# A layer-norm and adjacency product: neighbouring columns in two tiles, ends of chunks moved apart

### What does this kernel compute?

```python
h = jnp.maximum((x - mean(x)) / jnp.sqrt(var(x) + 1e-5), 0.0)   # row by row
x = x + (1.0 - 0.1) * (adj @ h) + 0.1 * L0_gnn_h
```

### What was edited?

A pair now takes 64 neighbouring columns per quadrant, the even ones in one tile and the odd ones in the other, with the rows of x dealt out alike, so a packet of x has two rows (1 KB). The order of windows mixes chunks 0 to 7, with ends three windows apart. The store and the residual loads are issued in halves by SyncE and ScalarE, the store one place earlier. The first window comes in three pieces, some of ScalarE's x loads are issued four places after the window before them, and the square root's function table is loaded ahead. Moments are handed on pair by pair. One of a chunk's nine plain pairs becomes a split pair of VectorE.

```diff
-    KINDS = ("PGGDGPGG" "PGGDGPGG" "PGGDGPPG" "PGGDGPGG")
+    PIECE = [range(0, 2), range(2, 4), range(4, 8)]
+    KINDS = ("PGGDGPGG" "PGGDGPGG" "PGGDGPDG" "PGGDGPGG")
...
     WINDOW = [(0, 0), (1, 0), (2, 0), (3, 0), (0, 1), (1, 1), (2, 1), (0, 2),
-              (1, 2), (2, 2), (0, 3), (3, 1), (1, 3), (3, 2), (2, 3), (3, 3)]
-    WINDOW += [(u, w) for u in range(4, CHUNKS) for w in range(WINDOWS)]
+              (1, 2), (2, 2), (0, 3), (3, 1), (3, 2), (1, 3), (4, 0), (4, 1),
+              (2, 3), (4, 2), (5, 0), (3, 3), (5, 1), (5, 2), (4, 3), (6, 0),
+              (6, 1), (5, 3), (6, 2), (7, 0), (6, 3), (7, 1), (7, 2), (7, 3)]
+    WINDOW += [(u, w) for u in range(8, CHUNKS) for w in range(WINDOWS)]
...
-    COPY_AFTER, BACK_AFTER, SUM_AFTER, WRITE_AFTER, STORE_AFTER = 5, 7, 11, 13, 15
+    COPY_AFTER, BACK_AFTER, SUM_AFTER, WRITE_AFTER, STORE_AFTER = 5, 7, 11, 13, 14
+    RESIDUAL_PLACE = [END[0] - WINDOWS * PAIRS] + [END[u] + STORE_AFTER for u in range(CHUNKS - 1)]
...
-    x_k = x.rearrange("(q t c) f -> q c t f", q=NQ, c=QUAD)
+    x_k = x.rearrange("(q g c t) f -> q c g t f", q=NQ, c=QUAD, t=T)
...
+        def store(eng, quadrants, u):
+            rows = slice(quadrants[0] * QUAD, (quadrants[-1] + 1) * QUAD)
+            eng.wait_ge(out_ready, u + 1)
+            eng.dma_start(out_m[u, rows], out_sb[rows, :].rearrange("p (s f) -> p s f", f=F)).then_inc(out_stored, 16)
+
+        def load_residual(eng, quadrants, u, to, of):
+            rows = slice(quadrants[0] * QUAD, (quadrants[-1] + 1) * QUAD)
+            if u > 0:
+                eng.wait_ge(out_ready, u)
+            eng.dma_start(to[rows, :].rearrange("p (s f) -> p s f", f=F), of[u, rows]).then_inc(res_loaded, 16)
...
-            load_x(act, half, 2)
-            load_first_piece(act, half, 1)
-            take_root(0)
-            for s in range(PLACES + COPY_AFTER + 1):
+            load_first_piece(act, half, 1)
+            act.wait_ge(const_ready, 1)
+            nc.scalar.activation(first_root[:, :], eps[:, :], ACT.Sqrt)
+            take_root(0)
+            load_x(act, half, 2)
+            load_first_piece(act, half, 2)
+            for s in range(PLACES + STORE_AFTER + 1):
                 if s == 2:
                     load_window(act, half, 1)
+                if s == 4:
                     load_x(act, half, X_AFTER_WINDOW[1])
-                if s == 6:
+                if s == 7:
                     load_window(act, half, 2)
...
-                        if v in X_AFTER_WINDOW:
-                            load_x(act, half, X_AFTER_WINDOW[v])
+                    if v in X_AFTER_WINDOW and s == (v - ADJ_RING + 1) * PAIRS + 4:
+                        load_x(act, half, X_AFTER_WINDOW[v])
...
-                    if s == (END[u - 1] + STORE_AFTER if u else END[0] - WINDOWS * PAIRS):
-                        load_residual(u)
+                    if s == END[u] + STORE_AFTER:
+                        store(act, half, u)
+                    if s == RESIDUAL_PLACE[u] + 1:
+                        load_residual(act, half, u, x_res, x_m)
+                    if s == RESIDUAL_PLACE[u] + 2:
+                        load_residual(act, half, u, h_res, h_m)
...
-                blocks = adj_sb[:, v % ADJ_RING, :, 2 * g * QUAD:2 * (g + 1) * QUAD]
+                group = 2 * g // T
+                blocks = adj_sb[:, v % ADJ_RING, :, group * T * QUAD:(group + 1) * T * QUAD]
+                blocks = blocks.rearrange("p j (c t) -> p t j c", t=T)[:, 2 * g % T:2 * g % T + 2]
...
                 nc.vector.transpose(to.rearrange("p t (j r) -> p t j r", r=QUAD),
-                                    blocks.rearrange("p j (t c) -> p t j c", c=QUAD)).then_inc(pair_turned, 1)
+                                    blocks).then_inc(pair_turned, 1)
```

More of the change, by code:

```diff
@@ L26, in gnn_layer_kernel @@
     BLOCKS = CHUNK // QUAD
+    T = 2
     W = 512
@@ L40, in gnn_layer_kernel @@
     VECTOR_LAG = 2
-    PIECES = 2
-    PW = W // PIECES
-    KINDS = ("PGGDGPGG" "PGGDGPGG" "PGGDGPPG" "PGGDGPGG")
+    PIECE = [range(0, 2), range(2, 4), range(4, 8)]
+    KINDS = ("PGGDGPGG" "PGGDGPGG" "PGGDGPDG" "PGGDGPGG")
     SPLIT_K = [k for k in range(CPAIRS) if KINDS[k] != "P"]
@@ L122, in gnn_layer_kernel @@
         eps = sb("eps", [P, 1])
-        stats = sb("stats", [P, MOST, 6])
+        first_root = sb("first_root", [P, 1])
+        stats = sb("stats", [P, 2, 2, 6])
         moments = sb("moments", [P, 2, MOST, 2])
@@ L139, in gnn_layer_kernel @@
         out_sb = acc_sb
-        first_piece_loaded = [sem(f"first_piece_loaded{b}") for b in range(PIECES)]
+        first_piece_loaded = [sem(f"first_piece_loaded{b}") for b in range(len(PIECE))]
         window_loaded = [sem(f"window_loaded{w}") for w in range(ADJ_RING)]
@@ L176, in load_first_piece @@
         def load_first_piece(eng, quadrants, b):
+            a, e = 2 * QUAD * PIECE[b][0], 2 * QUAD * (PIECE[b][-1] + 1)
             for q in quadrants:
-                eng.dma_start(adj_sb[q * QUAD:(q + 1) * QUAD, 0, :, b * PW:(b + 1) * PW],
-                              adj_v[0, q, 0, :, :, b * PW:(b + 1) * PW]).then_inc(first_piece_loaded[b], 16)
+                eng.dma_start(adj_sb[q * QUAD:(q + 1) * QUAD, 0, :, a:e],
+                              adj_v[0, q, 0, :, :, a:e]).then_inc(first_piece_loaded[b], 16)
         def load_x(eng, quadrants, lg):
@@ L183, in load_x @@
             for q in quadrants:
-                eng.dma_start(h_plain[q * QUAD:(q + 1) * QUAD, a:b, :, :].rearrange("p k t f -> p (k t) f"),
-                              x_k[q, :, 2 * a:2 * b, :]).then_inc(x_loaded[lg], 16)
+                eng.dma_start(h_plain[q * QUAD:(q + 1) * QUAD, a:b, :, :].rearrange("p (g k) t f -> p g (k t f)", k=T // 2),
+                              x_k[q, :, 2 * a // T:2 * b // T].rearrange("c g t f -> c g (t f)")).then_inc(x_loaded[lg], 16)
         def wait_window_free(eng, v):
@@ L213, in _ @@
             load_x(sp, half, 1)
+            load_first_piece(sp, half, 1)
             load_x(sp, half, 2)
-            load_first_piece(sp, half, 1)
+            load_first_piece(sp, half, 2)
             load_window(sp, half, 1)
@@ L225, in _ @@
                             load_x(sp, half, X_AFTER_WINDOW[v])
-                if s == END[0] - WINDOWS * PAIRS:
-                    load_residual(0)
                 for u in range(CHUNKS):
                     if s == END[u] + STORE_AFTER:
[L230 to L233, removed]
+                        store(sp, half, u)
+                    if s == RESIDUAL_PLACE[u]:
+                        load_residual(sp, half, u, x_res, x_m)
+                        load_residual(sp, half, u, h_res, h_m)
+            sp.wait_ge(out_stored, 32 * CHUNKS)
         @block.gpsimd
@@ L248, in layernorm_scales @@
                     pool.wait_ge(scales_ready, lg)
-                pool.wait_ge(moments_ready, lg + 1)
+                pool.wait_ge(moments_ready, GROUP[lg][-1] + 1)
                 nc.gpsimd.tensor_scalar(var_eps[:, :n], moments[:, i, :n, 1], EPS, 1.0, ALU.add, ALU.mult)
@@ L286, in take_root @@
                     act.wait_ge(const_ready, 2)
-                act.wait_ge(moments_ready, lg + 1)
+                act.wait_ge(moments_ready, GROUP[lg][-1] + 1)
                 nc.scalar.activation(root[:, lg % 2, :tiles_of(lg)], moments[:, lg % 2, :tiles_of(lg), 1], ACT.Sqrt,
@@ L321, in copy_acc @@
                 if u > 0:
-                    act.wait_ge(out_stored, 16 * u)
+                    act.wait_ge(out_stored, 32 * u)
                 nc.scalar.copy(acc_sb[:, :], acc[:, u % ACC_RING, :]).then_inc(acc_copied, 1)
[L326 to L329, removed]
             half = (2, 3)
@@ L367, in moments_of_pair @@
                 lg = GROUP_OF[k]
-                t = 2 * (k - GROUP[lg][0])
                 dve.wait_ge(x_loaded[lg], LOADED)
+                if k >= 2:
+                    dve.wait_ge(moments_ready, k - 1)
                 if k == GROUP[lg][0] and lg >= 2:
@@ L373, in moments_of_pair @@
                 for i in range(2):
-                    last = nc.vector.bn_stats(stats[:, t + i, :], h_plain[:, k, i, :])
+                    last = nc.vector.bn_stats(stats[:, k % 2, i, :], h_plain[:, k, i, :])
                 last.then_inc(stats_ready, 1)
@@ L381, in gather_moments @@
                 for i in range(2):
-                    last = nc.vector.bn_aggr(moments[:, lg % 2, t + i, :], stats[:, t + i, :])
-                if k == GROUP[lg][-1]:
-                    last.then_inc(moments_ready, 1)
+                    last = nc.vector.bn_aggr(moments[:, lg % 2, t + i, :], stats[:, k % 2, i, :])
+                last.then_inc(moments_ready, 1)
             def layernorm_recip(lg):
@@ L400, in turn_pair @@
                 if v == 0:
-                    if g % (PAIRS // PIECES) == 0:
-                        dve.wait_ge(first_piece_loaded[g // (PAIRS // PIECES)], LOADED)
+                    for b in range(len(PIECE)):
+                        if g == PIECE[b][0]:
```

(3 more changed lines are left out.)

### Where does the old version spend its time?

The page is one execution under the profiler, slowest core; times in us unless marked ns, Lnnn a source line. Parts: engine busy times, 40 slices in busy tenths (PEclk is TensorE's granted clock), DMA queues, the critical chain, the costliest instruction groups (busy, mean ns, idle before and its releaser), DMA issues.

```text
span 862.4 us, 8272 instructions
## 1 busy us (share of the span) xinstructions
PE 787.8 (91%) x2848; PEld 535.7 (62%) x2848; DVE 702.8 (81%) x765; ACT 424.5 (49%) x478; POOL 727.5 (84%) x353
## 2 busy tenths in 40 slices
PE   2757999999975999999999999899998999999997
PEld 0434665676743676676767666566665767666665
DVE  4657999998972898998989878886987979788795
ACT  2535777554422454545545454553544545454453
POOL 2557999799864899898989889798888979888896
PEclk9678999999997999999999999999999999999999
DMA  9999999999999999999999999999999999999970
GB/s 274 333 334 320 279 317 331 363 369 338 358 359 225 313 353 357 376 364 371 366 348 373 327 353 333 374 336 342 349 339 366 320 364 359 344 358 352 369 236 12
DMA packets 152810, 285.75 MB, mean 331 GB/s; under 512 B 5313, under 2 KB 17601, under 8 KB 152769
## 3 DMA queue, kind: packets, MB, share of 16 engines
q1 hardware_dynamic: 77536, 144.71, 52.2%
q10 hardware_dynamic: 75232, 140.52, 49.8%
HBM read 281.02 MB, written 4.19 MB: 331 GB/s over the span
## 4 chain that ended last, share of the span: by engine, by line
PE 37%; DMA 34%; DVE 16%; issue 4%; ACT 3%; ACTq 3%; POOL 1%; SPq 0%; DVEq 0%; POOLq 0%
DMA adj_sb<-in_adj_dram 28%; PE acc L488 12%; PE acc L497 8%; PE acc L502 8%; PE acc L511 8%; DVE raw_t L422 8%; DMA out_dram<-acc_sb 4%; DVE plain_t L422 3%; ACTq L184 2%; ACT a_hi L317 2%; DVE a_lo L430 2%; DVE turned L422 1%; DMA x_res<-in_x_dram 1%; DMA h_plain<-in_x_dram 1%; POOL a_lo L265 1%
## 5 line engine op out<-in xcount | busy, mean ns | idle before, releaser
L265 POOL TENSOR_TENSOR a_lo<-raw_t,a_hi 128x1024 fp32r<-128x1024 f32 x304 | 718.1, 2400 | 113.7 <-ACT a_hi L317 113.5
L317 ACT CAST a_hi<-raw_t 128x1024 fp32r<-128x1024 f32 x304 | 317.8, 1050 | 330.2 <-DVE raw_t L422 298.1
L422 DVE STREAM_TRANSPOSE raw_t<-adj_sb 128x1024 f32<-128x1024 f32 x304 | 361.2, 1211 | 8.3 <-PE acc L511 7.5
L488 PE MATMUL acc<-plain_t,h_plain 128*128 128x512 f32 x576 | 275.1, 600 | 26.4 <-DVE plain_t L422 26.4
L497 PE MATMUL acc<-a_hi,h_hi 128*128 128x512 f32 x736 | 258.8, 433 | 40.5 <-ACT a_hi L317 40.1
L511 PE MATMUL acc<-a_lo,h_hi 128*128 128x512 f32 x736 | 262.8, 439 | 0.0
L422 DVE STREAM_TRANSPOSE plain_t<-adj_sb 128x1024 f32<-128x1024 f32 x144 | 175.9, 1221 | 80.4 <-DMA adj_sb<-in_adj_dram 59.5
L502 PE MATMUL acc<-a_hi,h_lo 128*128 128x512 f32 x736 | 232.5, 398 | 3.1 <-DVE h_lo L395 3.1
L497 PEld LDWEIGHTS acc<-a_hi,h_hi 128*128 128x128 f32 x736 | 136.9, 192 | 108.1 <-ACT a_hi L317 63.8
L511 PEld LDWEIGHTS acc<-a_lo,h_hi 128*128 128x128 f32 x736 | 140.3, 191 | 63.3 <-issue 38.1
L488 PEld LDWEIGHTS acc<-plain_t,h_plain 128*128 128x128 f32 x576 | 109.2, 191 | 111.3 <-issue 84.7
(11 more groups left out here) (21 smaller groups left out, 47.6 us busy)
## 6 DMA issues: line engine op xcount, KB each, us to landing
adj_sb<-in_adj_dram SPq DMA_DIRECT2D x126, 1024.0 KB, 16.0
adj_sb<-in_adj_dram ACTq DMA_DIRECT2D x126, 1024.0 KB, 18.9
h_res<-in_L_gnn_h_dram SPq DMA_DIRECT2D x16, 256.0 KB, 10.7
x_res<-in_x_dram ACTq DMA_DIRECT2D x16, 256.0 KB, 14.3
out_dram<-acc_sb SPq DMA_DIRECT2D x16, 256.0 KB, 17.1
adj_sb<-in_adj_dram SPq DMA_DIRECT2D x4, 512.0 KB, 10.3
adj_sb<-in_adj_dram ACTq DMA_DIRECT2D x4, 512.0 KB, 10.9
h_plain<-in_x_dram SPq DMA_DIRECT2D x6, 256.0 KB, 19.6
```

The costliest lines, as they stand in the source:

```text
L265: nc.gpsimd.tensor_tensor(a_lo[:, i % RAW_RING, :, :], raw_t[:, i % RAW_RING, :, :], a_hi[:, i % HIGH_RING, :, :].bitcast(fp32), ALU.subtr ...
L317: nc.scalar.copy(a_hi[:, i % HIGH_RING, :, :], raw).then_inc(a_hi_ready, 1)
L422: nc.vector.transpose(to.rearrange("p t (j r) -> p t j r", r=QUAD), blocks.rearrange("p j (t c) -> p t j c", c=QUAD)).then_inc(pair_turned, 1)
L488: last = nc.tensor.matmul(acc[:, u % ACC_RING, :], h_plain[:, k, i, :], plain_t[:, slot, i, :], start=(k == 0 and i == 0), stop=False)
```

### What were the times without the change?

| what | value |
|---|---|
| median of 3 runs | 861.04 us (856.73 to 863.55) |
| profiled execution, its span | 864.22 us, 862.4 us |
| busy: TensorE, VectorE, ScalarE, GpSimd | 787.8, 702.8, 424.5, 727.5 us |
| moved by DMA | 285.75 MB, mean 331 GB/s |
| one pair turned, one subtraction (VectorE) | 1.21, 1.19 us |
| one subtraction (GpSimd) | 2.40 us |
| one high part (ScalarE) | 1.05 us |

### What was predicted before the run?

The prediction took TensorE and the adj loads as two close limits, with time won mainly where loads ran slow. Its sum was 861 - 6 - 5 - 1 - 1 = 848 us, range 835 to 858.

### Faster or slower?

Faster: a run takes 5.7% less time than it did.

The kernel after takes 809.36 us (median, 809.0 to 812.25) where the kernel before takes 858.88 us on the same chip: a ratio of 0.943, 95% interval 0.937 to 0.949. The prediction was 848 us, 835 to 858. The direction was right and the size was not: 50 us were gained where 13 were forecast.

The account below looks back on a forecast made before the run.

Parts of the forecast that it names:

- The loads' 345 GB/s set the pace: From 600 to 700 us TensorE is busy 94.6 us of 100, and the adj loads, at 345 GB/s, limit the kernel.
- 355 GB/s as their full rate: Load rate assumed reachable in the slow stretches, 60 to 110 us and 260 to 285 us, to size their savings.
- The halved stores give about 1 us.: At the end of the run, storing the output in halves saves about 1 us.
- The wait at the close ends goes: From 260 to 285 us an accumulator's copy waits for the previous store; spaced ends save 9.4 us, 6 kept.
- The start returns 5 of 8.7 us: From 60 to 110 us, at 293 GB/s, fewer, longer x packets issued later return 5 of 8.7 us.
- The split pair gives about 1 us: TensorE does six 0.24 us passes for four of 0.43 us, 0.3 us less, sixteen times; 1 us counted.
- VectorE's 19 us are hidden: Sixteen more subtractions of 1.2 us cost no time, as VectorE was busy only 82.4 of 100 us.
- The way to the other side, slower transposes of every second column: If VectorE's 512 transposes each take 0.15 us longer, VectorE sets the pace, about 885 us; chance of slower overall 0.08.

### Why was the prediction wrong?

The main cause of the 50 us is that the store and the residual loads now come in halves, one on each of the two DMA queues that also bring adj. With these transfers alone put back to whole ones, the changed kernel's ratio to the kernel before was 0.995, against 0.943 with the halves: 853.74 us in the executions that the ratio counts, 859.14 us in the median of all, where 809.36 us was reached. By themselves, in the kernel before and from chunk 4 on, the halves gave 17 us. The rest came from the new order of windows and the new start, which without the halves were worth next to nothing.

- **"The loads' 345 GB/s set the pace" late in the kernel; 355 GB/s as their full rate.** This is the step that failed. The 345 GB/s were not what the loads can do, so time could be won late in the kernel too. SyncE's queue carried 144.71 MB and ScalarE's 140.52 MB; in most of the late chunks ScalarE's queue ran dry for a few us, and one queue alone moved about 200 GB/s. The share of the DMA engines stood at 1.05 to 1.08 through all of it and hid this. With mirrored halves the loads brought 371 GB/s from 436 to 769 us, and a late chunk took 47.5 us in place of 50.9. The Trainium skill's page "DMA: Bandwidth & Descriptors", section "Specifications", gives about 358 GB/s as the HBM limit of one core, half of a stack's 716, near what the prediction read as full; the 371 GB/s measured here, with one core at work, lie above it, and the measurement decides.
- **"The halved stores give about 1 us."** This is the term that the failed step mis-sized, as it counted the end of the run alone: taking the halves away again cost 853.74 - 809.36 = 44 us (50 us by the medians of all executions). The halves alone, in the kernel before and from chunk 4 on, gave 858.8 - 841.66 = 17 us. The larger number holds because the other savings are only kept once the loads keep up. The Trainium skill's page "DMA: Bandwidth & Descriptors", section "Rules for kernel authors", advises against two transfers of disjoint partition halves, since both run on the same 16 engines, and for one of 128 partitions. Here the opposite was measured: the halves, one on each queue, won those 44 us, while with both halves on their old queue the changed kernel took 850.78 us, a ratio of 0.990 against 0.995. Evening out the bytes of the two queues, with the store and x still whole, brought back about two thirds (829.33 us, ratio 0.960); why the mirrored halves bring the last third is open.
- **The wait at the close ends goes: 9.4 us, of which 6 are kept.** The reason for the discount was right, and the size was wrong either way. The new order alone, in the kernel before, left 857.27 us of 858.8, since the uneven queues took back what was gained: in the traces the store of chunk 7 comes only 5.8 us earlier by it (462.7 for 468.6), where it comes 16.3 us earlier once the queues are even. Beside the halves it gave up to 16.6 us (841.66 to 825.07, a step that also halves the transfers of chunks 0 to 3).
- **The start returns 5 of 8.7 us.** This term was sized too small. In the traces the store of chunk 0 was issued 13.4 us earlier, of which one place, 1.5 us, is the store's own move; neither the new order nor the halves move it in the kernel before (198.1 us with the order alone and 198.4 us with both, where it was 197.8). Up to 110 us TensorE was busy 13.0 us more, of which 7.1 us lie between 25 and 60 us (28.65 for 21.59), a stretch that the prediction left out. The rate from 60 to 110 us rose from 293 to 358 GB/s, and the 7.58 us that ScalarE spent on one issue of x have gone. From 825.07 us, with order and halves in the kernel before, to the 809.36 us of the whole change 15.7 us are left, near to that. The start wasn't undone by itself, so which of its parts did it (longer packets of x, later issues, smaller first pieces, the early table) stays open.
- **The split pair gives about 1 us, VectorE's 19 us are hidden.** VectorE was busy 721.6 us of 807.2, 19 us more than before, and the time fell all the same. Late chunks with the old pairs and even queues took 47.6 us, with TensorE never idle; those of the changed kernel took 47.5, of which TensorE was busy 330.82 / 7 = 47.3. So the 0.3 us a chunk are there in TensorE's work and hardly in the time, since its loads now make it wait now and then; the pairs weren't changed back by themselves.
- **The way to the other side, slower transposes of every second column, did not happen.** A transpose into the split pairs' buffer took 1,216 ns where it took 1,211 ns, and 1,216 ns also with the old columns in the run with the halves alone. The 885 us forecast for that case do not follow from its terms either: 702.8 + 19 + 512 x 0.15 = 799 us of work for VectorE, less than the 848 us forecast.

### What carries over to other kernels?

Where two DMA queues bring halves of the same tile, give them equal bytes in everything else too: one queue with 0.25 MB a chunk more, 3% of its load, made about two thirds of the loss here (the ratio was 0.995 with whole transfers, 0.960 with equal bytes, 0.943 with mirrored halves). A busy share near 1 is not saturation, as 1.08 beside 237 GB/s shows; look at the bytes of each queue in stretches of a few us. And before a saving upstream is counted, ask whether the stage behind it can take it: the new order was worth nothing that the medians show with uneven queues, and up to 16.6 us with even ones.

### What did the runs show of the hardware that was not expected?

One queue alone moved about 200 GB/s where two moved 370, with the engines' share above 1 in either case. A load issued to a queue with 0.4 MB left to move began to move over 5 us later, so a queue could run dry with 2 MB issued to it. With the store and x in single transfers of 128 partitions, the loads fell to 277 to 333 GB/s on both queues for 4 to 8 us per chunk, even with equal bytes (829.33 us); with each transfer cut in two and mirrored this was gone. Why is not settled: the runs don't tell the shape of a transfer from the two queues' being at different places of a window.
